# Graph-attention keys as column strips, the gate inside ssm's second matrix, and a new order of work

## The edit

- Group "a" loses gate_a: two blocks (shift, scale) instead of three, in one strip product of 128 columns; its matrix has 512 KB instead of 768. gate_a moves to "r", shift_c to "q", whose strip product has 256 columns instead of 128 and whose load has 768 KB instead of 512.
- gat's keys for 20 tokens: instead of eight products of 20 columns with 128x128 weights, eight products with the 32 tokens as the weights and 128 columns in four strips, a copy by ScalarE, and one transpose.
- ssm: GpSimd multiplies ssm_w2 by the gate, once for each sequence; the bias comes in already gated, as four transposes for each sequence. VectorE adds the product to x in one step for each tile, where it took two (gated, residual).
- The loads and all engines' lists have a new order. The calls of front_warm go from 9 to 8, those of ssm_warm stay at 8.

```diff
-MOD_GROUPS = [("a", 0, 2, 3), ("r", MOD_AT["shift_ff"], 2, QUADS), ("q", MOD_AT["gate_ff"], 1, QUADS),
+MOD_GROUPS = [("a", 0, 1, QUADS), ("r", MOD_AT["gate_a"], 2, QUADS), ("q", MOD_AT["shift_c"], 2, 3),
               ("2", MOD_AT["shift_msa"], 3, QUADS), ("3", MOD_AT["film1_scale"], 2, QUADS)]
...
+                w_ssm_gated = [place(f"w_ssm_gated{b}", [P, 2, D], F32, at + 4 * n + 8 * D * b) for b in range(B)]
...
             load(wmod_a[:, :, :], A["wmod_a"], L["wmod_a"])
+            load(X[:, T:NT, :], xv[:, T:NT, :], L["x1"])
             load(s5_b[:, :, :, :], A["s5_b"], L["s5_b"])
-            load(X[:, T:NT, :], xv[:, T:NT, :], L["x1"])
             load(wmod_r[:, :, :], A["wmod_r"], L["wmod_r"])
+            load_piece(0)
             load(s5_c[:, :, :], A["s5_c"], L["s5_c"])
+            load(w_qpart[:, :, :], A["w_qpart"], L["w_qpart"])
+            load(wmod_2[:, :, :], A["wmod_2"], L["wmod_2"])
+            load_piece(1)
             load_bias()
-            load(w_qpart[:, :, :], A["w_qpart"], L["w_qpart"])
-            load_piece(0)
-            load_piece(1)
-            load(wmod_2[:, :, :], A["wmod_2"], L["wmod_2"])
             load_piece(2)
             load(wmod_3[:, :, :], A["wmod_3"], L["wmod_3"])
+            load_adj(0)
+            load(w_gat_k[:, :, :], A["w_gat_k"], L["w_gat"])
             load_piece(3)
-            load_piece(5)
-            load_adj(0)
+            load(w_vproj[:, :, :], A["w_vproj"], L["w_att"])
+            load_adj(1)
             load_piece(4)
-            load_adj(1)
-            load(w_vproj[:, :, :], A["w_vproj"], L["w_att"])
-            load(w_gat_k[:, :, :], A["w_gat_k"], L["w_gat"])
             load_piece(8)
             load_piece(6)
+            load_piece(5)
+            load_ssm()
             load_piece(7)
-            load_ssm()
+            load_piece(9)
+            load_piece(10)
+            load_piece(13)
+            load_piece(11)
             load_piece(12)
...
+            def ssm_gated_w(b):
+                pool.wait_ge(L["w_ssm"], 16)
+                pool.wait_ge(gates_ready, GATES.index("ssm"))
+                pool.tensor_tensor(w_ssm_gated[b][:, :, :], w_ssm[:, K * D:2 * K * D].rearrange("p (m d) -> p m d", m=2),
+                                   gates[:, GATES.index("ssm") - 1, b, :].unsqueeze(1).broadcast_to([P, 2, D]),
+                                   ALU.mult).then_inc(ss["gated_w"], 1)
...
+            def gat_key_rows(b):
+                act.wait_ge(ga["key_row_psum"], b + 1)
+                act.activation(key_rows[:, b, :], OUT[b][:, 0:P], ACT.Copy).then_inc(ga["key_rows"], 1)
...
             def ssm_open(b):
                 pe.wait_ge(x_ready[b], x_count("gat", T - 1))
+                pe.wait_ge(mod_ready, GROUP["2"] + 1)
                 for t in range(T):
-                    bias_in("ssm", out_of("ssm", T * b + t), t == 0)
+                    for k in range(K):
+                        pe.matmul(OUT[b][:, t * D + k * P:t * D + (k + 1) * P],
+                                  ssm_gbias[:, k, b:b + 1].broadcast_to([P, P]), ident[:, :], is_transpose=True,
+                                  start=(t == 0 and k == 0), stop=False, skip_group_check=True)
 
             def ssm_down(b, t):
+                pe.wait_ge(ss["gated_w"], b + 1)
                 for m in range(2):
                     pe.wait_ge(ss["g_ready"], 2 * b + m + 1)
-                    mm = pe.matmul(out_of("ssm", T * b + t), hs[b][:, m, t * P:(t + 1) * P], ssm_w2(m), start=False,
+                    mm = pe.matmul(out_of("ssm", T * b + t), hs[b][:, m, t * P:(t + 1) * P], w_ssm_gated[b][:, m, :], start=False,
                                    stop=(m == 1), skip_group_check=True)
                 mm.then_inc(out_psum[b], 1)
...
-                for d in range(2):
-                    for m in range(K):
-                        g = 2 * d + m
-                        group(OUT[b][:, 256 + g * NONGT:256 + (g + 1) * NONGT],
-                              [(w_gat_k[:, k, d * D + m * P:d * D + (m + 1) * P], hT[:, b, k, 0:NONGT])
-                               for k in range(K)], ga["k_psum"] if g == 3 else None)
+                for k in range(K):
+                    for g in range(QUADS):
+                        mm = pe.matmul(OUT[b][QUAD * g:QUAD * (g + 1), 0:P], hT[:, b, k, 0:QUAD],
+                                       w_gat_k[:, k, g * P:(g + 1) * P], start=(k == 0), stop=(k == K - 1),
+                                       tile_position=(0, QUAD * g), skip_group_check=True)
+                mm.then_inc(ga["key_row_psum"], 1)
+
+            def gat_key_columns(b):
+                pe.wait_ge(ga["key_rows"], b + 1)
+                pe.transpose(OUT[b][:, D:D + P], key_rows[:, b, :], ident[:, :]).then_inc(ga["k_psum"], 1)
...
             first_warm(10)
             front_warm(2)
+            front_warm(2)
+            front_warm(2)
             s5_open(0)
+            transposes("s5", 0)
+            mod_rows_a()
             front_warm(2)
-            mod_rows_a()
             mod_columns("a")
-            front_warm(2)
-            transposes("s5", 0)
-            front_warm(2)
             transposes("s5", 1)
             front_warm(2)
+            s5_open(1)
+            s5_in_mm(0)
+            mod_rows_r()
+            transposes("s5", 2)
+            transposes("s5", 3)
             front_warm(2)
-            front_warm(2)
-            front_warm(2)
-            s5_in_mm(0)
-            s5_open(1)
-            mod_rows_r()
-            s5_skip(0)
-            transposes("s5", 2)
-            gate_rows(0)
             mod_columns("r")
             front_warm(2)
-            transposes("s5", 3)
+            gate_rows(0)
+            s5_in_mm(1)
+            mod_rows_q()
+            s5_skip(0)
+            mod_columns("q")
             s5_out_mm(0)
-            mod_rows_q()
-            s5_in_mm(1)
-            mod_columns("q")
+            gate_rows(1)
+            mod_rows_2()
             s5_skip(1)
+            front_warm(2)
             transposes("ff0", 0)
             transposes("ff0", 1)
-            gate_rows(1)
-            mod_rows_2()
+            mod_columns("2")
+            front_warm(2)
+            s5_out_mm(1)
             up("ff0", 0, 0, ("hi",), first=True)
             up("ff0", 0, 1, ("hi",), first=True)
-            mod_columns("2")
+            up("ff0", 0, 1, ("h_lo", "w_lo"), last=True)
...
             gat_k(0)
             gat_q(0, 1)
+            gat_key_columns(0)
             gat_q(0, 0)
+            gat_nz(1)
             gat_transposes(2)
...
             ssm_up(0)
             ssm_warm(2)
-            vp_product(0)
+            ssm_warm(2)
             ssm_down(0, 0)
             ssm_down(0, 1)
-            ssm_warm(2)
-            ssm_warm(2)
             transposes("ssm", 2)
             transposes("ssm", 3)
-            ssm_warm(2)
             ssm_open(1)
             vp_product(1)
             ssm_up(1)
-            ssm_warm(2)
             transposes("ff2", 0)
             transposes("ff2", 1)
+            ssm_warm(2)
             ssm_down(1, 0)
             ssm_down(1, 1)
-            ssm_warm(2)
             up_hi("ff2", 0, 0)
-            ssm_warm(2)
             up_lo("ff2", 0, 0)
...
+            ssm_warm(2)
+            ssm_warm(2)
+            ssm_warm(2)
             up_hi("ff2", 1, 0)
             up_lo("ff2", 1, 0)
+            ssm_warm(2)
             up_hi("ff2", 1, 1)
             up_lo("ff2", 1, 1)
+            transposes("att", 0)
+            transposes("att", 1)
             down_hi("ff2", 1, 0)
             down_hi("ff2", 1, 1)
-            transposes("att", 0)
-            transposes("att", 1)
             down_lo("ff2", 1, 0)
             down_lo("ff2", 1, 1)
             att_qk(0, 1)
             att_qk(0, 0)
...
-                mod_links(mod_group("r"))
+                dve.wait_ge(mod_ready, GROUP["r"] + 1)
                 mod_links(ts(one_ff[:, :, :], v("scale_ff"), 1.0, None, ALU.add))
-                mod_links(stt(MS[:, 1, :, :], v("scale_c"), 1.0, one_ff[:, :, :], ALU.add, ALU.mult),
-                      dve.tensor_tensor(MH[:, 1, :, :], v("shift_c"), one_ff[:, :, :], ALU.mult))
-                dve.tensor_tensor(MH[:, 1, :, :], MH[:, 1, :, :], v("shift_ff"), ALU.add).then_inc(mod_ready, 1)
+                mod_links(stt(MS[:, 1, :, :], v("scale_c"), 1.0, one_ff[:, :, :], ALU.add, ALU.mult))
...
-                mod_group("q").then_inc(mod_ready, 1)
+                mod_links(mod_group("q"))
+                mod_links(dve.tensor_tensor(MH[:, 1, :, :], v("shift_c"), one_ff[:, :, :], ALU.mult))
+                dve.tensor_tensor(MH[:, 1, :, :], MH[:, 1, :, :], v("shift_ff"), ALU.add).then_inc(mod_ready, 1)
...
+            def ssm_residual(b, t):
+                i = T * b + t
+                wait_out(dve, "ssm", i)
+                dve.tensor_tensor(X[:, i, :], X[:, i, :], out_of("ssm", i), ALU.add).then_inc(x_ready[b], 1)
...
-            gated("ssm", 0, 0)
```

(156 more changed lines are left out.)

146 lines of the change are left out of this document (71 added, 75 removed).

## The computation

```python
# layer 0; t is the conditioning vector
shift_a, scale_a, gate_a, shift_ff, scale_ff, gate_ff = jnp.split(t @ Wm + bm, 6, axis=-1)
a_y = _s5(_ln(y) * (1 + scale_a[:, None]) + shift_a[:, None], ...)
y = y + gate_a[:, None] * a_y
y_norm = _ln(y) * (1 + scale_c[:, None]) + shift_c[:, None]
h = gelu((y_norm * (1 + scale_ff[:, None]) + shift_ff[:, None]) @ W1 + b1)
y = y + gate_ff[:, None] * (h @ W2 + b2)
# layer 1, for each of two directions
kv = self_feat[:, :20]
kh = (kv @ Wk.T + bk).reshape(B, 20, 16, 16)
# layer 2
h = gelu(norm @ ssm_w1 + ssm_b1)
x = x + gate_msa[:, None] * (h @ ssm_w2 + ssm_b2)
```

## The kernel as it stood

| what | before |
|---|---|
| time, median of 3 | 170.32 us |
| profiled execution, time | 169.93 us |
| its span (slowest core, core 1) | 168.1 us |
| spans of the eight cores | 165.9 to 168.1 us |
| PE busy | 155.6 us (93%) |
| DVE busy | 111.4 us (66%) |
| ACT busy | 99.7 us (59%) |
| POOL busy | 50.1 us (30%) |
| products of the zero tile (L831) | 44, 14.1 us of PE |
| the chain that ended last: PE | 79% |

### Profiler output for the unedited kernel

The page is one execution under the profiler, slowest core; times in us unless marked ns, Lnnn a source line. Parts: engine busy times, 40 slices in busy tenths (PEclk is TensorE's granted clock), DMA queues, the critical chain, the costliest instruction groups (busy, mean ns, idle before and its releaser), DMA issues.

```text
span 168.1 us, 3105 instructions; the slowest of 8 cores (165.9 to 168.1 us)
## 1 busy us (share of the span) xinstructions
PE 155.6 (93%) x1147; PEld 137.7 (82%) x1147; DVE 111.4 (66%) x300; ACT 99.7 (59%) x213; POOL 50.1 (30%) x47
## 2 busy tenths in 40 slices
PE   6669999999999998999899999999789989799992
PEld 2336768879999998998789878899679968799992
DVE  0858799847889868999992564858647456415131
ACT  3413627998777626354338649859458367777700
POOL 7201066157110655064356355101510510100000
PEclk9978999999999999999999999999999999999999
DMA  4999996398029300007700300000000000000012
GB/s 123 284 308 344 332 331 245 96 245 323 3 73 304 126 4 0 0 2 209 290 5 0 125 4 0 0 0 4 0 2 0 2 0 4 0 0 0 4 36 89
DMA packets 5070, 16.46 MB, mean 98 GB/s; under 512 B 544, under 2 KB 1696, under 8 KB 4672
## 3 DMA queue, kind: packets, MB, share of 16 engines
q1 hardware_dynamic: 5056, 16.27, 30.1%
HBM read 15.74 MB, written 0.52 MB: 97 GB/s over the span
## 4 chain that ended last, share of the span: by engine, by line
PE 79%; DVE 9%; DMA 4%; issue 2%; ACT 2%; POOL 1%; SPq 1%; DVEq 0%
PE bank L1011 18%; PE bank L1044 17%; PE bank L809 10%; PE bank L822 5%; DMA wmod_a<-in_wmod_a 4%; PE bank L831 4%; PE bank L851 3%; PE bank L1184 3%; PE bank L825 3%; PE bank L863 2%; PE bank L1062 2%; PE bank L1149 2%; PE bank L1074 2%; PE bank L1164 1%; PE bank L935 1%
## 5 line engine op out<-in xcount | busy, mean ns | idle before, releaser
L481 POOL TENSOR_TENSOR w_lo_ff<-w_ring,w_hi_ff 128x1024 fp32r<-128x1024 f32 x10 | 24.3, 2434 | 30.5 <-ACT w_hi_ff L579 30.5
L645 ACT ACTIVATE g_hi<-bank,first 128x256 fp32r<-128x256 f32 x40 | 17.1, 488 | 9.1 <-PE bank L1011 9.0
L1652 DVE TENSOR_TENSOR g_lo<-bank,g_hi 128x512 fp32r<-128x512 f32 x20 | 13.5, 687 | 11.7 <-ACT bank L648 11.7
L488 POOL TENSOR_TENSOR rstd<-var_eps,half_neg 128x2 f32<-128x2 f32 x12 | 8.3, 691 | 39.5 <-DVE var_eps L1442 20.6
L1044 PE MATMUL bank<-w_hi_ff,g_hi 128*128 128x256 f32 x80 | 19.9, 285 | 0.0
L1044 PE MATMUL bank<-w_lo_ff,g_hi 128*128 128x256 f32 x80 | 19.7, 282 | 0.0
L648 ACT ACTIVATE bank<-bank,first 128x256 f32<-128x256 f32 x40 | 16.7, 474 | 0.0
L1044 PEld LDWEIGHTS bank<-w_hi_ff,g_hi 128*128 128x128 f32 x80 | 15.2, 190 | 0.3 <-ACT g_hi L645 0.2
L831 PE MATMUL bank<-quiet 128*128 128x512 bf16 x44 | 14.1, 442 | 1.4 <-POOL quiet L452 1.4
L1044 PEld LDWEIGHTS bank<-w_lo_ff,g_hi 128*128 128x128 f32 x80 | 15.2, 190 | 0.0
L1011 PE MATMUL bank<-h_hi,w_hi_ff 128*128 128x256 f32 x80 | 13.2, 289 | 1.5 <-issue 1.0
(11 more groups left out here) (226 smaller groups left out, 382.9 us busy)
## 6 DMA issues: line engine op xcount, KB each, us to landing
w_ring<-in_piece SPq DMA_DIRECT2D x13, 512.0 KB, 8.1
wmod<-in_wmod SPq DMA_DIRECT2D x1, 1536.0 KB, 17.4
wmod_r<-in_wmod_r SPq DMA_DIRECT2D x1, 1024.0 KB, 11.4
wmod<-in_wmod SPq DMA_DIRECT2D x1, 1024.0 KB, 20.9
adj<-in_adj SPq DMA_DIRECT2D x2, 440.0 KB, 7.9
wmod_a<-in_wmod_a SPq DMA_DIRECT2D x1, 768.0 KB, 7.5
X<-in_x SPq DMA_DIRECT2D x2, 256.0 KB, 5.8
w_qpart<-in_w_qpart SPq DMA_DIRECT2D x1, 512.0 KB, 11.4
```

Source lines behind the costliest of these rows:

```text
L481: pool.tensor_tensor(piece(w_lo, i), w_ring[:, i % RING, 0:PIECES[i][2]], piece(w_hi, i), ALU.subtract).then_inc(w_lo_ready, 1)
L488: pool.tensor_tensor(rstd[:, own], var_eps[:, own], half_neg[:, :], ALU.pow).then_inc(rstd_ready[b], 1)
L645: act.activation(g_hi[b][:, 2 * j + i, :], bank[:, i * NTOK:(i + 1) * NTOK], MLPS[n][1], bias=col(f"{n}_b1", 2 * j + i)).then_inc(g_ready[ ...
L1652: dve.tensor_tensor(g_lo[b][:, 2 * j:2 * j + 2, :].rearrange("p m n -> p (m n)"), PS[2 + u][:, :], g_hi[b][:, 2 * j:2 * j + 2, :].rearrang ...
```

## Expected

PE was taken to bound the kernel almost everywhere, busy for 93% of the span. 170.3 - 2.3 - 1.9 + 0.4 - 0.4 - 0.8 = 165.3 us, taken as 165.6 for a small new wait; range 163.3 to 168.8 us.

## Measured

Faster: a run takes 1.7% less time than it did.

The changed kernel takes 167.07 us (median of 4 runs, 166.75 to 167.64) where the kernel before takes 170.14 us beside it. The ratio is 0.9834, with a 95% interval of 0.98 to 0.9868: 3.07 us faster. The forecast was 165.6 us in a range of 163.3 to 168.8 us, so direction and range hold and the gain is two thirds of the 4.7 us expected. Left out of the medians here are three executions in which the cores of one die had a much lower granted clock, or whose time was over 1.5% above the kernel's fastest: one of 171.70 us in the first experiment, one of 186.27 us with gat's keys put back, and one of 187.53 us with GpSimd's products moved.

What follows compares the result with a forecast made beforehand.

Steps and rivals of the forecast that it cites:

- s5's first product starts 3 us earlier and 2.3 us of it are kept: Front: smaller first load, shorter group a strip product and new order start it 3 us earlier; about 2.3 us kept.
- 0.4 us more from a call of zero products: Zero products: one call of front_warm less saves 0.4 us.
- the keys as strips save 1.9 us: gat's keys: strip product 0.65 us plus transpose about 0.11 us, against 1.69 us; two sequences save 1.9 us, copy hidden.
- ssm's change is worth nothing but 0.4 us of dearer bias: ssm: bias as four transposes costs some 0.4 us; VectorE's two saved multiplications per sequence count nothing, TensorE's list being full.
- the waits for h_lo and for the scaling shrink by 0.8 us: TensorE's waits for h_lo and the weights' scaling, 0.9 and 0.8 us: the new order takes about half, 0.8 us.
- The way to the slower side: First MLP: later fourth weight piece and larger group q hold TensorE, front's gain is lost, 171.2 us; chance of slower 0.07.

Runs made afterwards that it cites:

- the first experiment: The changed kernel with everything up to the end of the first MLP put back (groups, loads, all engines' lists), seam not mended: 169.79 us, ratio 0.9991 to the kernel before.

## Review

### Why the prediction was right in direction and too large

**The main cause.** The kernel is 3.07 us faster because TensorE reaches gat 1.6 us earlier and because the later stages lose another 1.5 us. With everything up to the end of the first MLP put back, and the rest left changed, the kernel took 168.69 us, against 167.07 us changed and 170.2 us before; set against the kernel before that ran beside each, the front's part is 1.2 us and not 1.6, so the halves are known to a few tenths. The front's gain is waiting time filled with work: TensorE waited 0.3 to 2.7 us for group a's matrix on the eight cores before and 0 to 0.9 us after, and on core 1 its waits in the first 30 us fall from 4.8 us (2.7 for group a's matrix, 1.4, 0.5, 0.2) to 2.3 us (1.4, 0.7, 0.2). Of the later stages gat loses 1.1 us of its own work (31.59 to 31.32 us in the mean, with a product of 0.86 us taken over from ssm), att 0.4 and ff3 0.1.

**That s5's first product starts 3 us earlier and 2.3 us of it are kept, with 0.4 us more from a call of zero products.** The mechanism was right, the size was that of one core, and the 0.4 us had nothing behind them: the list has as many calls as before, and 44 such products run before and after. On core 1 that product started at 12.09 us instead of 15.82 (15.98 in the chain) and gat's keys at 57.82 us instead of 60.55, the 2.7 us of the forecast. In the mean of the eight cores it started 2.1 us earlier and 1.6 us were kept. Core 1 was not like the others: it waited 2.7 us for group a's matrix, where the other seven waited 0.3 to 2.1 us, and then ran from 12 to 14 us at a granted clock of 0.50, where the others had 1.00. The smaller first load is the minor part of the gain: with 256 KB put in front of it gat's keys started at 58.37 us and the kernel took 167.45 us. The load of group r, which lands at 14.21 us on core 1, now stands in the chain.

**What the slowest core hides.** The low clock does count in the metric, for it makes the slowest core. In 20 executions of the kernel before, 31 of the 160 cores had a mean clock of 0.99 or less; they took 168.3 us in the mean, the others 166.9 us, and one of them was the slowest in 17 of the 20. In the four executions of the changed kernel no core was below 0.996. The metric gained no more than the mean of the cores all the same, because another spread took the place of this one: the slowest core still stood 1.2 us above the mean, in the profiled execution by the collision told below; with that removed it stood 0.8 us above.

**That the keys as strips save 1.9 us.** This is the step that failed most. The products of one sequence take 0.64 us instead of 1.86 in TensorE's order of time, as forecast, and the transpose 0.27 to 0.33 us where 0.11 were set; but the forecast put all of TensorE's saving on the path. With the keys alone put back gat took 31.9 us, against 30.8 us on those cores of the changed kernel that are free of the collision told below, and 31.6 to 32.1 us on the others: the strips are worth 1.1 us on the first and nothing on the second, which set the time. The kernel with the old keys took 167.3 us, 0.3 us more than the changed one, less than the runs can tell apart. In the stretch of gat TensorE is busy 1.65 us less and idle 0.6 us more: 0.4 us waiting for ScalarE's copy of the second sequence's key rows, which was taken for hidden, and 0.3 us for VectorE's split of h_lo. TensorE was busy for 31.16 of the 31.91 us with the old keys, so the other engines' work just kept up behind it, and that slack was smaller than what was taken away.

**That ssm's change is worth nothing but 0.4 us of dearer bias.** For the exchange as a whole this was off by the 0.4 us alone: ssm and ff2 together fall from 26.97 to 26.12 us, and one product of 0.86 us moved out into gat, so nothing is gained and nothing lost. The reason given does not carry over to the new order. In the old list six of eight calls of zero products stood in ssm, beside VectorE's two extra steps; the new one has three there. With VectorE's two steps put back into the new order the kernel took 172.65 us, 5.6 us more: 3.4 us in the stage itself (13.77 instead of 10.40 us), of which 2.0 us go away when GpSimd's split is kept off VectorE's normalisation, and the rest, as far as the stages show it, with the lower granted clock that followed TensorE's 3.1 us gap on five cores. The change and the order of the list belong together. No run has the change in the old order, so what it is worth there is not shown.

**A collision that the forecast did not have.** On half of the cores gat took 31.6 to 32.1 us instead of 30.8. There a piece of the weights landed late and GpSimd's new product with the gate came later. On core 1 VectorE's h_lo split began 0.06 us after this product and took 1.77 us instead of 0.68. With GpSimd's products moved elsewhere gat took 31.0 us on all cores and the kernel 166.33 us. The Trainium skill describes this in "SBUF — State Buffer", section "Who interferes with whom": a VectorE instruction with two inputs in SBUF contends with a GpSimd instruction that reads SBUF, over ports that only one of them can hold, and the order of issue decides who is blocked. This case's traces agree: on core 1 the split of two SBUF tensors ended 0.55 us after GpSimd's product was over, while the addition that reads PSUM took its usual 0.75 us under a running split of GpSimd's.

**That the waits for h_lo and for the scaling shrink by 0.8 us.** This held in size. The 0.8 us wait for the scaling is gone, and with the old keys in the new order TensorE is idle for 0.75 us in gat instead of 1.32; in att it is idle for 1.9 us instead of 2.1. The wait for h_lo did not shrink: att has one of 1.1 us where it had one of 0.9.

**The way to the slower side**, that the late fourth piece and the larger group q give the front back (171.2 us), did not happen: the stage from ff0's first product to gat's keys fell from 30.37 to 28.59 us. The waits list of core 1 has no wait of the first MLP for a weight piece.

### What to carry to other kernels

Read the price of a wait on several cores, not on the slowest of one execution, when a load ends it: here 2.7 us on the core that was shown and 0.3 to 2.1 us on the other seven. Where TensorE's list is nearly full, as here, ask for each saving which engine arrives next behind it, and how much later: 1.65 us of products taken away gave 1.1 us of stage on half of the cores and nothing on the others, which set the time. Before work is given to GpSimd, look at which VectorE instructions with all inputs in SBUF can meet it if a load is late; one split of 2.34 us in the wrong place cost 2.0 us, and its postponement moved the cost to the next.

### What the runs showed that was not expected

- VectorE's 0.74 us normalisation, issued 0.08 us after GpSimd's split, took 2.74 us; two of them in a row against two splits (4.71 us) took 4.78 us. Two additions of two SBUF tensors each went from 0.74 to 1.48 us. A reduction (0.81 us) and the operations that read PSUM kept their length to 0.05 us beside a running split of GpSimd. Where VectorE came first, GpSimd paid: in the kernel before, on core 0, a split issued 0.24 us after h_lo took 2.69 us instead of 2.4, and h_lo its 0.68 us. A blocked instruction can show as a long one (1.77 us on core 1) or as one that starts late: on core 7 the h_lo split starts at 58.93 us, 0.02 us after GpSimd's product ended, and takes 0.68 us.
- The stages of a given order repeat to a few hundredths of a microsecond over cores and kernels (ssm 10.39 to 10.41 us in six kernels); in the changed kernel nearly all spread between cores arises in the front (28.58 to 29.49 us to ff0's first product) and through that one collision. Which cores were late changed between kernels: 1, 3, 5 and 7 in one execution, 0, 2, 4 and 6 with s5's matrix loaded first.
- After 3.1 us without a product TensorE's granted clock fell to 0.50 on five of eight cores, and stayed at 1.00 on three with the same gap; on the five the stage was up to 2.3 us longer. In the front of the kernel before and of the two with everything up to the end of the first MLP put back, four of the five cores that had waited 2.4 to 2.7 us for group a's matrix fell to 0.50 afterwards, and the fifth and all those that had waited less kept 1.00. In the changed kernel, where TensorE on core 1 is busy for all of the 10.68 us from 89.98 to 100.66 us, all eight cores had a mean of 0.997 or more.
- The sixteen rows of a sequence's key products took 0.64 us as strips of 32 with 128 columns, and 1.86 us with 128x128 weights and 20 columns.
